# Softplus sums moved from GpSimd to accumulating DMAs, and PSUM banks dealt out anew

**Profiler page.** One profiled execution on the slowest core, in us unless ns is written; L12 is line 12 of the kernel. 1 busy time (PEld: TensorE's weight loads), 2 busy tenths in 40 slices (PEclk: granted clock), 3 DMA queues, 4 the chain that ended last, 5 costly groups with the idle time before them and its releaser, 6 DMA issues.

```text
span 5129.6 us, 55546 instructions
## 1 busy us (share of the span) xinstructions
PE 4197.8 (82%) x13184; PEld 2434.0 (47%) x13184; DVE 4480.0 (87%) x5290; ACT 3556.8 (69%) x6434; POOL 4458.4 (87%) x3768
## 2 busy tenths in 40 slices
PE   3358888888888888888888888888888888888899
PEld 1134544454544454554445544444454444554455
DVE  4989999889988889999989989899999889999961
ACT  4567676777776777776777776777776777776653
POOL 4999898988988998898998989999898998898960
PEclk6579999999999999999999999999999999999999
DMA  4767676767676666676666677666676766676750
GB/s 124 161 140 152 148 151 150 152 135 148 150 153 148 150 139 147 147 153 149 151 138 144 151 151 152 148 141 147 148 152 151 151 138 146 149 155 147 155 120 9
DMA packets 253459, 735.86 MB, mean 143 GB/s; under 512 B 30240, under 2 KB 30512, under 8 KB 252528
## 3 DMA queue, kind: packets, MB, share of 16 engines
q0 software_dynamic: 147456, 536.94, 53.1%
q1 hardware_dynamic: 105584, 194.39, 13.2%
HBM read 176.52 MB, written 17.83 MB: 38 GB/s over the span
## 4 chain that ended last, share of the span: by engine, by line
POOL 60%; issue 17%; DMA 9%; PE 6%; DVE 4%; ACT 3%; POOLq 1%; SPq 0%; DVEq 0%; ACTq 0%
POOL hbuf L845 38%; DMA yacc<-hbuf 9%; POOL yacc L856 6%; POOL half_bn L855 3%; PE f_ps L268 3%; POOL zs L888 3%; POOL dt L892 3%; DVE hbuf L723 2%; POOL yacc L867 2%; POOL ln_scale L830 1%; PE f_ps L302 1%; POOL t_acc L882 1%; POOL o_n L879 1%; DVE dtu L699 1%; PE r_ps L321 1%
## 5 line engine op out<-in xcount | busy, mean ns | idle before, releaser
L845 POOL TENSOR_TENSOR hbuf<-hbuf,c_s 128x1024 f32<-128x1024 f32 x1024 | 2699.6, 2636 | 45.8 <-DVE hbuf L723 27.3
L723 DVE TENSOR_TENSOR_SCAN hbuf<-da,dbu_ps 128x512 f32<-128x512 f32 x2048 | 2381.6, 1204 | 226.7 <-DMA yacc<-hbuf 201.6
L481 ACT ACTIVATE da<-dt,vec 128x508 f32<-128x508 f32 x2048 | 1347.2, 708 | 39.1 <-DVE hbuf L723 22.5
L713 DVE TENSOR_TENSOR dbu_ps<-dtu,b_ps 128x512 f32<-128x512 f32 x2048 | 1319.3, 684 | 39.3 <-issue 31.1
L268 PE MATMUL f_ps<-t_t,w_s 128*128 128x512 f32 x2048 | 1092.7, 668 | 300.4 <-DVE t_acc L681 242.0
L521 ACT ACTIVATE h<-f_ps,bn 128x512 f32<-128x512 f32 x1024 | 783.8, 769 | 660.0 <-PE f_ps L268 657.8
L302 PE MATMUL f_ps<-wo_s,h 128*128 128x256 f32 x4096 | 1060.9, 388 | 0.9 <-ACT h L521 0.9
L856 POOL DMA_DIRECT2D yacc<-hbuf x1024 | 914.8, 893 | 109.8 <-issue 109.3
L268 PE MATMUL f_ps<-h,w_s 128*128 128x512 f32 x2048 | 941.0, 597 | 22.8 <-DVE t_acc L681 21.8
L302 PEld LDWEIGHTS f_ps<-wo_s,h 128*128 128x128 f32 x4096 | 762.4, 197 | 216.9 <-issue 131.6
L268 PEld LDWEIGHTS f_ps<-t_t,w_s 128*128 128x128 f32 x2048 | 410.2, 207 | 808.0 <-issue 398.6
(11 more groups left out here) (88 smaller groups left out, 3821.0 us busy)
## 6 DMA issues: line engine op xcount, KB each, us to landing
yacc<-hbuf POOLq DMA_DIRECT2D x1024, 512.0 KB, 5.7
c_s<-c_hbm SPq DMA_DIRECT2D x512, 256.0 KB, 3.5
x_in<-in_x SPq DMA_DIRECT2D x32, 512.0 KB, 5.5
t_acc<-in_x SPq DMA_DIRECT2D x32, 512.0 KB, 7.5
out_y<-t_acc SPq DMA_DIRECT2D x32, 512.0 KB, 5.8
w_s<-in_w SPq DMA_DIRECT2D x2, 2048.0 KB, 9.8
wo_s<-in_wo SPq DMA_DIRECT2D x1, 2048.0 KB, 16.4
w_in_s<-in_w_in SPq DMA_DIRECT2D x1, 1024.0 KB
```

Of the source, the lines that this page charges most:

```text
L481: ins = act.activation(by_time(da[s % 2][:, d, :], 1), by_time(dt[par][:, d, :], 1), ACT.Exp, scale=a_neg[:, d, s:s + 1])
L713: dve.tensor_tensor(dbu_ps[:, c % 2, :], dtu[par][:, c, :], b_ps[s % 2][:, :], ALU.mult).then_inc(dbu_done, 1)
L723: dve.tensor_tensor_scan(hbuf[s % 2][:, c, :], da[s % 2][:, c, :], dbu_ps[:, c % 2, :], 0.0, ALU.mult, ALU.add).then_inc(scan_done, 1)
L845: pool.tensor_tensor(h, h, c, ALU.mult).then_inc(hp_done, 1)
```

**Starting point.**

| engine | busy us | share of the span |
|---|---|---|
| TensorE (PE) | 4197.8 | 82% |
| VectorE (DVE) | 4480.0 | 87% |
| ScalarE (ACT) | 3556.8 | 69% |
| GpSimd (POOL) | 4458.4 | 87% |

**Task.**

```python
# x: (2, 128, 64, 256); a Mamba block along the 128 times, then 8 experts, each token by all of them
xp, z = split(ln(x) @ W_in.T)                     # 512 channels each
u  = silu(causal_conv4(xp) + b_conv)
dt_raw, B, C = split(u @ W_xproj.T)               # 16 each
dt = softplus(dt_raw @ W_dt.T + b_dt)
for t in range(128):                              # state h: 512 channels x 16
    h = h * exp(dt[t] * A) + dt[t] * B[t] * u[t]
    y[t] = h @ C[t]
x = x + ln((y + u * D) * silu(z) @ W_out.T) * gamma + beta
w = softmax(mean_batch(ln(x)) @ Wr + br)
x = x + sum_e w[e] * (relu(bn(relu(bn(ln(x) @ W1[e]))) @ W2[e]) @ Wo[e] + bo[e])
```

**Change tried.** The softplus parts are made with the opposite sign (-w, so that log(-w * -1) and the compensation are summed by additions alone). GpSimd's four sums of `zs`, `yacc` and `dt` become two accumulating DMAs of 128 x 2048 into `dt`, one of the compensation at step 10 and one of the logarithm at step 12, each behind a small add. `b_ps` becomes one bank, and `r_ps` two, which the uses take in alternation; `wait_bank` waits for the reader of the use before the last one.

```diff
-        b_ps = [ps(f"b_ps{i}", [P, G]) for i in range(2)]
+        b_ps = ps("b_ps", [P, G])
-        r_ps = ps("r_ps", [P, G])
+        r_ps = [ps(f"r_ps{i}", [P, G]) for i in range(2)]
...
+        TURN_X, PROJ_X, OUT, ROWS, DELTA, TURN_T, ROUTE, Z, R_USES = 0, 2, 6, 8, 9, 13, 15, 16, 20
...
-                if not (first(k, 1) and s < 2):
-                    pe.wait_ge(dbu_done, DC * (DS * k + s - 1))
-                pe.matmul(b_ps[s % 2][:, :], sel_r[:, s:s + 1].to_broadcast([P, P]), rows_r[par][:, :],
+                if not (first(k, 1) and s == 0):
+                    pe.wait_ge(dbu_done, DC * (DS * k + s))
+                pe.matmul(b_ps[:, :], sel_r[:, s:s + 1].to_broadcast([P, P]), rows_r[par][:, :],
...
+                def wait_bank(at):
+                    n, at = k, at - 2
+                    while not (at >= 0 and used(n, at)):
...
+                    if at < PROJ_X:
+                        pe.wait_ge(xt_ready, KC * (n + 1) + at - TURN_X + 1)
+                    elif at < OUT:
+                        pe.wait_ge(conv_done, DC * (n + 1) + at - PROJ_X + 1)
...
+                    elif at < TURN_T:
+                        pe.wait_ge(relu_done, DC * (n + 1) + at - DELTA + 1)
...
                 def project_dt(d):
                     if d == 0:
                         pe.wait_ge(rows_ready, p + 1)
-                    else:
-                        pe.wait_ge(relu_done, DC * p + d)
-                    pe.matmul(r_ps[:, :], w_dt_r[:, d * P:(d + 1) * P], rows_r[1 - par][:, :],
+                    wait_bank(DELTA + d)
+                    pe.matmul(r_ps[1 - d % 2][:, :], w_dt_r[:, d * P:(d + 1) * P], rows_r[1 - par][:, :],
...
-                        act.activation(w2, e2, ACT.Identity, bias=1.0).then_inc(w_ready, 1)
+                        act.activation(w2, e2, ACT.Identity, scale=-1.0, bias=consts[:, 5, 0:1]).then_inc(w_ready, 1)
...
-                        act.activation(log[:, :, :], log[:, :, :], ACT.Ln).then_inc(ln_ready, 1)
+                        act.activation(log[:, :, :], log[:, :, :], ACT.Ln, scale=-1.0).then_inc(ln_ready, 1)
...
-                    if project and s == 11:
+                    r = dt[1 - par][:, :, :]
+                    if project and s == 10:
+                        pool.wait_ge(comp_ready, p + 1)
+                        pool.tensor_tensor(half_bn[:, 2:3], consts[:, 0, 0:1], consts[:, 0, 0:1], ALU.add)
+                        pool.dma_start(r, yacc[1 - par][:, :, :], accum_op=ALU.add).then_inc(comp_added, 16)
+                    if project and s == 12:
                         pool.wait_ge(ln_ready, p + 1)
-                        for h in range(2):
-                            l, c = zs[:, two(h), :], yacc[1 - par][:, two(h), :]
-                            pool.tensor_tensor(l, l, c, ALU.subtract).then_inc(l_ready, 1)
-                    l, r = zs[:, two(half), :], dt[1 - par][:, two(half), :]
-                    if project and s in (12, 13):
-                        pool.wait_ge(l_ready, 2 * p + 1 + half)
-                        pool.tensor_tensor(r, r, l, ALU.add).then_inc(dt_ready, 1)
+                        pool.wait_ge(comp_added, 16 * (p + 1))
+                        pool.tensor_tensor(half_bn[:, 3:4], consts[:, 0, 0:1], consts[:, 0, 0:1], ALU.add)
+                        pool.dma_start(r, zs[:, :, :], accum_op=ALU.add).then_inc(dt_ready, 16)
```

More of the change, by code:

```diff
@@ L82, in build @@
         bn = sb("bn", [P, 2, 2, NE, KC])
-        consts = sb("consts", [P, 5, TILES])
+        consts = sb("consts", [P, 6, TILES])
         half_bn = sb("half_bn", [P, NE * KC])
@@ L140, in build @@
         xd_ps, hi_ready, rows_ready = map(sem, ["xd_ps", "hi_ready", "rows_ready"])
-        dt_ps, relu_done, e_ready, w_ready, ln_ready, comp_ready, l_ready, dt_ready = map(
-            sem, ["dt_ps", "relu_done", "e_ready", "w_ready", "ln_ready", "comp_ready", "l_ready",
+        dt_ps, relu_done, e_ready, w_ready, ln_ready, comp_ready, comp_added, dt_ready = map(
+            sem, ["dt_ps", "relu_done", "e_ready", "w_ready", "ln_ready", "comp_ready", "comp_added",
                   "dt_ready"])
@@ L304, in layer3, with out_projection @@
                 mm.then_inc(l3_ps, 1)
-            def out_projection(half):
+            def out_projection(half, bank):
                 for j in range(2):
@@ L309, in out_projection @@
                     for c in range(DC):
-                        mm = pe.matmul(r_ps[:, j * DM:(j + 1) * DM], yacc_f[:, c, tile * P:(tile + 1) * P],
+                        mm = pe.matmul(bank[:, j * DM:(j + 1) * DM], yacc_f[:, c, tile * P:(tile + 1) * P],
                                        w_out_s[:, c, :], start=(c == 0), stop=(c == DC - 1))
@@ L350, in expert_part, with used @@
                         layer3(n, (pair + 1) % NE, half, follows)
+                def used(n, at):
+                    if not isinstance(n, int):
+                        return True
+                    if at in range(TURN_X, OUT) or at in range(ROWS, TURN_T):
+                        return -1 <= n <= NG - 2
+                    if at >= Z:
+                        return 0 <= n <= NG - 1
+                    return 1 <= n <= NG
+                def wait_bank(at):
+                    n, at = k, at - 2
+                    while not (at >= 0 and used(n, at)):
+                        if at < 0:
+                            n, at = n - 1, at + R_USES
+                            if isinstance(n, int) and n < -1:
+                                return
+                        else:
+                            at -= 2
+                    if at < PROJ_X:
+                        pe.wait_ge(xt_ready, KC * (n + 1) + at - TURN_X + 1)
+                    elif at < OUT:
+                        pe.wait_ge(conv_done, DC * (n + 1) + at - PROJ_X + 1)
+                    elif at < ROWS:
+                        pe.wait_ge(o_copied, 4 * (n - 1) + 2 * (at - OUT) + 2)
+                    elif at < DELTA:
+                        pe.wait_ge(rows_ready, n + 2)
+                    elif at < TURN_T:
+                        pe.wait_ge(relu_done, DC * (n + 1) + at - DELTA + 1)
+                    elif at < ROUTE:
+                        pe.wait_ge(tt_ready, KC * (n - 1) + at - TURN_T + 1)
+                    elif at < Z:
+                        pe.wait_ge(lg_step, LG_STEPS * (n - 1) + 1)
+                    else:
+                        pe.wait_ge(zs_ready, DC * n + at - Z + 1)
                 def turn_x(c):
@@ L354, in turn_x @@
                         pe.wait_ge(ln_out[LN_C], p + 1)
[L355 to L358, removed]
-                    else:
-                        pe.wait_ge(xt_ready, KC * p + 1)
-                    turn(r_ps, x_in, c).then_inc(xt_ps, 1)
+                    wait_bank(TURN_X + c)
+                    turn(r_ps[c], x_in, c).then_inc(xt_ps, 1)
                 def project_x(d):
@@ L365, in project_x @@
                         pe.wait_ge(xt_ready, KC * (p + 1))
-                    else:
-                        pe.wait_ge(conv_done, DC * p + d)
-                    in_projection(r_ps[:, :], d * P, x_t[1 - par]).then_inc(xp_ps, 1)
+                    wait_bank(PROJ_X + d)
+                    in_projection(r_ps[d % 2][:, :], d * P, x_t[1 - par]).then_inc(xp_ps, 1)
                 def project_out(half):
-                    if half == 1:
-                        pe.wait_ge(o_copied, 4 * f + 2)
-                    else:
+                    if half == 0:
                         pe.wait_ge(gated, 2 * (f + 1))
[L375 to L379, removed]
+                    wait_bank(OUT + half)
+                    out_projection(half, r_ps[half])
                 def project_rows():
                     pe.wait_ge(u_ready, DC * (p + 1))
-                    if mix:
-                        pe.wait_ge(o_copied, 4 * f + 4)
+                    wait_bank(ROWS)
                     for c in range(DC):
-                        mm = pe.matmul(r_ps[:, :], w_x_s[:, c, :], dtu[1 - par][:, c, :],
+                        mm = pe.matmul(r_ps[0][:, :], w_x_s[:, c, :], dtu[1 - par][:, c, :],
                                        start=(c == 0), stop=(c == DC - 1))
@@ L392, in project_dt @@
                         pe.wait_ge(rows_ready, p + 1)
-                    else:
-                        pe.wait_ge(relu_done, DC * p + d)
-                    pe.matmul(r_ps[:, :], w_dt_r[:, d * P:(d + 1) * P], rows_r[1 - par][:, :],
+                    wait_bank(DELTA + d)
+                    pe.matmul(r_ps[1 - d % 2][:, :], w_dt_r[:, d * P:(d + 1) * P], rows_r[1 - par][:, :],
                               start=True, stop=True).then_inc(dt_ps, 1)
                 def turn_t(c):
-                    if c == 1:
-                        pe.wait_ge(tt_ready, KC * f + 1)
-                    else:
+                    if c == 0:
                         pe.wait_ge(ln_out[LN_T], f + 1)
[L403 to L407, removed]
+                    wait_bank(TURN_T + c)
```

(44 more changed lines are left out.)

**Outcome.** Run time went down by 0.76%.

The kernel after takes 5104.49 us, median of four runs (5093.29 to 5113.78), against 5143.65 us before: 0.9924 of the time, interval 0.9910 to 0.9938. It is faster by 39 us, where 134 us were forecast.

A forecast was written before the change was run, and what follows sets the result against it. GpSimd and VectorE, both nearly full and each waiting for the other, were taken to bound the kernel. A gain of 190 us, less about 55 us for the single B bank, gave likeliest 5010 us, range 4930 to 5140.

The forecast's parts named there:

- the step that failed: Queue of the running sums: the two large transfers delay a few sums by some us, landing well before the next reader; unpriced.
- The work taken from GpSimd: GpSimd, per group: 10.3 us of subtractions and additions removed, 2.3 to 4.1 us of DMAs added; 6 to 8 us lost.
- floor at 4955 us: Whole kernel: gain capped at 190 us over 32 groups, so the time would not fall below near 4955 us.
- the cap: VectorE's scans waiting for GpSimd's product and its DMA to leave a state buffer: 5.9 us a group.
- the single bank for B: B's broadcast must fall in a gap of about 2.4 us between steps; expected to return about 55 us of the gain.
- The second bank: Two projection banks remove TensorE's softplus and convolution read waits, 89.0 us for the first; VectorE mostly waits for expert results.
- The other two terms: The 190 us gain from GpSimd's lost work, and the 55 us returned to B's one bank.
- The other side: TensorE misses the gap between steps by 0.5 us in each of 512: 256 us added, about 5210 us; slower, chance 0.17.

**Why the prediction was wrong on the size of the gain.**

**The main cause: the new 1 MB transfers lie in the queue ahead of the running sums.** The running sums are GpSimd's transfers of 512 KB, two in each state step, that add the products to `yacc`. The forecast said that the new transfers would delay a few of these sums by some us, and gave that no price: this is the step that failed. The sum issued 4.2 us after the first transfer frees a state buffer which the scan two steps later is about to need. It landed in 9.3 us instead of 4.4, the scan stood for 4.5 us in the group followed in the timeline, 3.7 us in the mean of the middle groups, and 30 of the 32 groups have such a wait of over 3 us. With the transfers cut to 64 KB, the issues and waits left as they were, the kernel took 4955.0 us instead of 5104.5: 145 us hung on the bytes, each time taken against the kernel before that ran beside it. In the group followed the sum lay behind the transfer: from 2159 to 2162 us all 75 packets that moved were of 8 KB, as the transfer's are, and none of the sum's 4 KB. The forecast looked at the reader of the transfers' own result, who has time, and not at the next user of the queue, who has none. The second transfer makes the sum of step 12 as late, 8.9 us to its landing in the mean, but costs no wait here: after the first stall the scan that needs it comes 2.9 us behind the landing.

Transfers on another queue are not free of it either, so the delay isn't one of the common queue alone, and no run puts the new transfers on a queue of their own. The loads of C land in 3.5 us in the median before and after, but two of the 16 loads in a group are issued while a 1 MB transfer is under way; these take 6.3 and 6.5 us in the mean of the middle groups, and 3.5 us with transfers of 64 KB. No wait is put down to them. The Trainium skill, in "DMA: Bandwidth & Descriptors", section "Queues, rings and completion order", has each DMA engine take turns, packet by packet, between the queues that it has work for. The trace bears this out in part: in the group followed, packets of both queues move between 2165 and 2167 us, 138 of the load of C and 81 of GpSimd's, but the load, issued at 2161.63 and landed 7.6 us later, moved none from 2162 to 2164.7, until the 1 MB transfer had landed.

**The work taken from GpSimd was sized rightly.** 6 to 8 us a group were forecast; 10.3 us went and 3.4 us came, 6.9 us net. An issue of 1 MB takes 1.20 us, against 0.90 us for 512 KB; but it isn't the bytes that make it longer, as the transfers of 64 KB took 1.20 us too.

**The gain had no floor at 4955 us.** The forecast capped it by VectorE's wait for GpSimd, 5.9 us a group, 190 us in all. With two banks for B and one for the projections, as before, and transfers of 64 KB, the kernel took 4930.6 us, 210 us under the 5140.2 us of the kernel before beside it. That 190 and 210 are near is partly luck, as the time came from other places. The wait that was to be the cap fell only from 5.9 to 3.6 us a group. VectorE's waits for expert results, in its weighted sums of them, fell from 98.6 to 28.0 us in 3600 us, 4.2 to 1.1 us a group. VectorE's own work shrank as well: its two operations of 2048 columns in each group (L734 and L762 of the kernel before) took 3.02 and 2.38 us in place of 3.67 and 3.15. A wait is put down to what came last; that much of what came last was late for the same reason is likely, but not shown.

**The banks: another price by another path.** 55 us were forecast to go back to the single bank for B. No run has that bank without the second one for the projections, so what was measured is both together. Beside the full transfers they cost 65 us (0.9924 of the time before, against 0.9797 with the banks put back), beside small transfers 21 us, and without the DMAs, where the banks alone took 5154.9 us for 5140.2, 15 us. That 65 is near 55 is luck, as most of it comes only with the stall, which the forecast didn't price. The path was to be VectorE waiting for B, which hardly occurs. TensorE waits instead, 435 us in 3600, for the last product before it may write B, and the expert and router matmuls behind it are late: ScalarE waits 616.0 us for the first of them, 467.0 us with the banks of before and the same transfers. The second bank did what it was forecast to do, as TensorE's waits for the softplus reads, 89.0 us before, are gone; but this didn't outweigh the rest in any pair of runs. The stall of the scan makes it worse: in the group followed TensorE stands 6.8 us, its granted clock is 0.50 when it goes on, and the router takes 3.42 us, where with two B banks and the same stall the clock was 1.00, it took 1.84 us and nobody waited.

**The sum.** The DMA route without its bytes and without the new banks is worth 0.9601, which is 205 us of 5143.65. The banks take 21 us of that, the bytes another 145, and 39 us are left. The forecast had 190 less 55. The direction was right, and the time, 5104.49 us, lies in the range of 4930 to 5140 us, which allowed gains from 4 to 214 us; but the likeliest time of 5010 us was 94 us off, because the step on the transfers, 145 us, stood in the sum at nothing. The other two terms were off by less and the other way, by 15 and 34 us.

**The other side didn't come.** The forecast's slower case, TensorE missing the gap between two steps by 0.5 us in each of 512 steps, would have given 5210 us. The banks alone were 15 us slower.

**What to carry to other kernels.**

Moving sums from an engine to accumulating DMAs isn't paid in issue time alone: ask which transfer is issued next on the same queue, how soon its landing is waited for, and how much slack that wait has in the trace. Before the change the sum of step 10 landed 2.0 us before its scan in the mean, and the new transfer made it 4 us later. A buffer that is free just in time for its own reader can still be too few for the engine that fills it, because what stands behind in that engine's order waits too: with one bank for B VectorE wasn't short of B, but TensorE stood 435 us in 3600. Two changes priced one by one can cost more together, so each belongs in a run of its own.

**What the hardware showed that was not expected.**

A subtraction of 16 columns on VectorE (the logits less their maximum, both from SBUF) took 3.01 us in one group after the change, and 1.13 us in the same place with the DMAs alone and the banks of before. Both times it ended with GpSimd's product: at 2179.55 us beside 2179.51, and at 2151.70 us beside 2151.66. The lines of the first case, from the timelines of VectorE and GpSimd of the kernel after:

```profile
2176.54 3.01 DVE L761 TENSOR_TENSOR lg<-lg,sm 128x16 f32<-128x16 f32 x1
...
2176.85 2.66 POOL L860 TENSOR_TENSOR hbuf<-hbuf,c_s 128x1024 f32<-128x1024 f32 x1
```

The Trainium skill, in "SBUF — State Buffer", section "SBUF: two separate sides", has VectorE operations with two SBUF inputs and GpSimd operations hold a shared pair of ports one at a time, for a whole instruction. These ends agree with it, though no run here takes GpSimd's product away, and in the first case VectorE's start lies 0.31 us ahead of GpSimd's, so the starts alone don't tell why VectorE came second. The products with B, which read one operand from PSUM, stay at 0.68 us in all six kernels.

An accumulating transfer of 64 KB lands in 5.4 us and one of 1 MB in 10.0 us, issue included, so sixteen times the bytes take less than twice the time; what hurts is the 4 to 5 us by which the next transfer in the queue is later.
